# Eight output transposes moved out of the Newton iterations, and mean corrections put ahead of the last covariance

### What does this kernel compute?

```python
x = x + deform_conv_bn_relu_pointwise(_gn(x))       # gives x1
x = x + attention(_gn(x))                           # 32 groups of 2 channels

def attention(x):                                   # per image
    xc  = x - x.mean(axis=-1, keepdims=True)
    cov = einsum('bcm,bdm->bcd', xc, xc) / M        # 64 x 64
    Y, Z = cov / trace(cov), I
    for i in range(5):                              # Newton-Schulz square root
        T = 0.5 * (3 * I - Z @ Y)
        Y_new = Y @ T
        if i < 4: Z = T @ Z
        Y = Y_new
    v = (Y * sqrt(trace(cov))).mean(axis=1)
    hidden = relu(w1 @ v + b1)
    a = sigmoid(w2 @ hidden + b2)
    return a[:, :, None, None] * x
```

### What does the change do?

On TensorE the sums for the means come ahead of the last group of `x1_t`, and the corrections for the means ahead of the covariance of the last pair; VectorE takes the last sum of the ReLU ahead of its last copy. Six of the eight transposed pieces stand in the group norm's chain, with a filler matmul (`stay_busy(1, 2)`: one 128x128 f32 product whose result nobody reads) behind each two of them; the other two come behind the last round and behind the product with the pooled vector. ScalarE copies the first two pieces ahead of the square root, the next two behind it, two in rounds 1 and 2, and two ahead of the hidden layer.

```diff
@@ ScalarE
+            for j in range(2):
+                copy_natural(j)
             act.wait_ge(gn2_vps, 1)
             nc.scalar.activation(sd3[:], pstat[:, 48:48 + T], ACT.Sqrt, bias=eps[:], scale=0.5).then_inc(gn2_sd, 1)
-            for j in range(5):
+            for j in range(2, 4):
                 copy_natural(j)
...
-                if k < 3:
-                    copy_natural(5 + k)
+                if k in (1, 2):
+                    copy_natural(3 + k)
+            for j in range(6, B):
+                copy_natural(j)
             act.wait_ge(hid_ps, 1)
@@ TensorE
             finish_group(4)
-            finish_group(5)
-            covariance(2)
             pe.wait_ge(wst_ok, 1)
             pe.wait_ge(rs_ok, T)
...
             last.then_inc(sums_ps, 1)
-            covariance(3)
+            finish_group(5)
+            covariance(2)
             pe.wait_ge(mc_ok, 1)
             mm(pstat[:, 56:56 + T], pairm[:], mc[:], start=True, stop=True).then_inc(gm_ps, 1)
             for t in range(T):
-                last = remove_means(t)
-            last.then_inc(cov_ps, 1)
+                remove_means(t)
+            covariance(3).then_inc(cov_ps, 1)
             natural(0)
             natural(1)
+            stay_busy(1, 2)
             pe.wait_ge(gn2_q, 1)
             mm(pstat[:, 48:48 + T], pairm[:], q3[:], start=True, stop=True).then_inc(gn2_vps, 1)
             natural(2)
+            natural(3)
+            stay_busy(1, 2)
             pe.wait_ge(rhs3_ok, 1)
             mm(ps[:, 3, 0:T * C + T], blockones[:], rhs3[:], start=True, stop=True).then_inc(row_ps, 1)
-            natural(3)
             natural(4)
+            natural(5)
+            stay_busy(1, 2)
...
-                if k < 3:
-                    natural(5 + k)
+            natural(6)
             pe.wait_ge(t_ok, 2 * ITERS)
...
             last.then_inc(vec_ps, 1)
+            natural(7)
             pe.wait_ge(vec_ok, 1)
@@ VectorE
             relu_sums(2)
+            relu_sums(3)
             copy_group(4)
-            relu_sums(3)
```

More of the change, by code:

```diff
@@ L755, in covariance @@
                             m = xt[:, 3 * t + k, hh, C * par:C * par + C]
-                            mm(pcov[C * par:C * par + C, t], m, m, start=(t == 0 and k == 0 and hh == 0), stop=False)
+                            last = mm(pcov[C * par:C * par + C, t], m, m, start=(t == 0 and k == 0 and hh == 0),
+                                      stop=(t == T - 1 and k == 2 and hh == 1))
+                return last
             def remove_means(t):
@@ L761, in remove_means @@
                 for par in range(2):
-                    last = mm(pcov[C * par:C * par + C, t], sapart[:, 2 * t + par], srn[:], start=False, stop=(t == T - 1))
-                return last
+                    mm(pcov[C * par:C * par + C, t], sapart[:, 2 * t + par], srn[:], start=False, stop=False)
             def natural(j):
```

### What did one profiled run look like?

The page is one execution under the profiler, slowest core; times in us unless marked ns, Lnnn a source line. Parts: engine busy times, 40 slices in busy tenths (PEclk is TensorE's granted clock), DMA queues, the critical chain, the costliest instruction groups (busy, mean ns, idle before and its releaser), DMA issues.

```text
span 104.0 us, 2280 instructions
## 1 busy us (share of the span) xinstructions
PE 84.8 (82%) x851; PEld 58.7 (56%) x851; DVE 76.8 (74%) x247; ACT 61.0 (59%) x123; POOL 19.3 (19%) x43
## 2 busy tenths in 40 slices
PE   5997999999999999999506997769996599996100
PEld 4785644545555555447303997669985477884100
DVE  6659679399999999999999985999166472333410
ACT  2245575989998998768795905193220466351530
POOL 7956990000000000000007780000000000000000
PEclk9999999999999999999995579999999655589955
DMA  2683635998887955931100500000000000000065
GB/s 66 177 321 86 168 81 116 238 217 247 205 192 183 197 161 131 257 117 55 59 3 0 154 7 0 0 0 0 0 6 3 0 0 6 0 0 0 0 261 193
DMA packets 5483, 10.16 MB, mean 98 GB/s; under 512 B 1217, under 2 KB 2273, under 8 KB 5473
## 3 DMA queue, kind: packets, MB, share of 16 engines
q1 hardware_dynamic: 4784, 9.29, 32.5%
q0 software_dynamic: 528, 0.45, 1.7%
q10 hardware_dynamic: 160, 0.30, 0.9%
HBM read 1.92 MB, written 5.14 MB: 68 GB/s over the span
## 4 chain that ended last, share of the span: by engine, by line
PE 62%; DVE 14%; ACT 7%; POOL 6%; issue 5%; ACTq 1%; POOLq 0%; DVEq 0%
PE ps L679 37%; PE ps L722 6%; PE ps L811 5%; PE ps L652 4%; PE ps L771 3%; PE ps L756 3%; POOL slot_map L428 2%; ACT L609 1%; PE ps L801 1%; POOL slot_offset L432 1%; ACT relu_out L592 1%; ACT result L631 1%; DVE result L1102 1%; DVE first_slot_weights L1096 1%; ACTq L52 1%
## 5 line engine op out<-in xcount | busy, mean ns | idle before, releaser
L679 PE MATMUL ps<-gmap,w_off_taps 128*64 128x288 f32 (+1 forms) x384 | 38.3, 414 | 0.8 <-DVE w_off_taps L918 0.8
L679 PEld LDWEIGHTS ps<-gmap,w_off_taps 128*64 128x64 f32 (+1 forms) x384 | 19.8, 133 | 18.6 <-issue 6.1
L428 POOL DMA_INDIRECT slot_map<-gmap_scratch,gather_rows x1 | 2.4, 2352 | 39.4 <-DVE gather_rows L997 39.4
L492 ACT COPY rows_at_x<-x_differences 128x864 f32<-128x864 f32 x8 | 7.4, 920 | 3.9 <-DVE x_differences L926 2.1
L949 DVE COPY_PREDICATED rows_at_x<-positive_offsets,x_differences 128x864 f32<-128x864 int32 x8 | 9.2, 1151 | 0.2 <-ACT positive_offsets L503 0.2
L713 PE MATMUL ps<-ident,x_pairs 128*96 128x128 f32 x48 | 7.6, 334 | 0.0
L713 PEld LDWEIGHTS ps<-ident,x_pairs 128*96 128x96 f32 x48 | 7.3, 211 | 0.6 <-issue 0.4
L485 ACT ACTIVATE gmap<-x_pairs,gn_shift,gn_rstd 64x576 f32<-64x576 f32 x8 | 7.0, 874 | 0.5 <-DVE gn_shift L908 0.4
L503 ACT ACTIVATE positive_offsets<-ps 128x576 f32<-128x576 f32 x8 | 5.2, 652 | 3.3 <-PE ps L679 3.0
L517 ACT ACTIVATE abs_offsets<-offsets 128x576 f32<-128x576 f32 x8 | 6.6, 824 | 0.4 <-DVE row_difference L953 0.2
L722 PE MATMUL ps<-w_pw_blocks,relu_out 128*96 128x128 f32 x48 | 6.0, 277 | 0.9 <-ACT relu_out L592 0.9
(11 more groups left out here) (195 smaller groups left out, 159.0 us busy)
## 6 DMA issues: line engine op xcount, KB each, us to landing
offset_scratch<-offsets SPq DMA_DIRECT2D x8, 288.0 KB, 3.3
hmap<-gmap SPq DMA_DIRECT2D x16, 98.0 KB, 2.5
gmap_scratch<-gmap SPq DMA_DIRECT2D x8, 196.0 KB, 3.2
gmap<-gmap SPq DMA_DIRECT2D x7, 189.0 KB, 2.9
x_pairs<-in_x_dram SPq DMA_DIRECT2D x4, 288.0 KB, 3.2
out_dram<-result SPq DMA_DIRECT2D x4, 288.0 KB, 2.6
w_off_natural<-in_L_conv_w_off_dram ACTq DMA_DIRECT2D x2, 144.0 KB, 3.6
w_natural<-in_L_conv_w_dram POOLq DMA_DIRECT2D x4, 2.0 KB, 2.4
```

Of the source, the lines that this page charges most:

```text
L492: nc.scalar.copy(rows3(hrow[:, par]), windows(dx[:, par, 0:HH, 0:W], 3, MC - 1)).then_inc(left_ok, 1)
L679: return mm(ps[out, 2 * par + chunk, 0:Q], wt[rows, slot, out], conv_window(gmap[rows, b], at, NP), start=start, stop=stop)
```

### How long did it take before?

| | us |
|---|---|
| measured, median of 3 runs (lowest, highest) | 108.56 (107.42, 109.17) |
| the profiled execution's own time | 105.87 |
| its span | 104.0 |
| PE busy, share of the span | 84.8, 82% |
| DVE busy | 76.8, 74% |
| ACT busy | 61.0, 59% |
| PE idle ahead of the group mean's matmul (L791) at 78.39 | 0.29 |
| one ACT copy of a transposed piece (L601) | 0.404 |
| ACT table load (L609), from 85.06 | 1.28 |
| ACT copy behind it (L612), from 86.36 | 0.27 |
| mean granted TensorE clock | 0.891 |

### What was expected?

One dependent chain, priced largely by TensorE's granted clock, was taken to set the end. Savings of 0.3, 0.6 and 2.2 us less 0.2 us made 2.9, cut to 2.4 us: 106.2 us predicted, range 104.6 to 108.2.

### Did it help?

Faster: a run takes 3.1% less time than it did.

| | before | after |
|---|---|---|
| measured, median of 10 runs each (lowest, highest), us | 107.50 (105.82, 109.64) | 102.86 (102.20, 103.44) |
| the profiled execution's own time, us | 105.87 | 103.77 |
| its span, us | 104.0 | 100.7 |
| its mean granted TensorE clock | 0.891 | 0.938 |

The ratio of after to before is 0.9687, 95% interval 0.9637 to 0.9738: faster by 3.1%. The ratio leaves out executions more than 1.5% above the fastest of their kernel; the kernel before had several of these, so the two medians stand further apart (102.86 / 107.50 = 0.957). The times of the two profiled executions differ by 2.1 us and their spans by 3.3: a launch also takes time outside its span, 1.9 us in the one before and 3.1 us in the one after (1.8 to 3.1 us over the executions of the kernel after).

A forecast was written before the change was run, and what follows sets the result against it.

The forecast's parts named there:

- Filling the holes of the group norm's chain holds the clock: Group norm: transposes and three fillers in its holes were expected to keep TensorE's clock at the upper level, 2.4 GHz.
- A loop with less work may lose the clock midway: Newton rounds: with less TensorE work the clock might fall midway, so 2.4 us was taken as the saving.
- the sum of 2.9 us: Whole chain: the saving expected with the clock held, from covariance hole, row matmul and Newton part, less the tail's copy.
- A Newton part at the upper clock takes 8.1 us: Newton part: four rounds of 1.9 us plus 0.4 us for extra copies, 2.2 us less than 10.3 us.
- the first round's extra copies: First Newton round: copies priced at 0.4 us on top of four rounds of 1.9 us.
- The hole closed ahead of the covariance gives 0.3 us: Ahead of the covariance: closing a TensorE hole of 0.29 us was to save 0.3 us.
- the row matmul 0.6: Matmul over the rows: about half its 1.24 us was to go at the upper clock, saving 0.6 us.
- The last copy ahead of the hidden layer costs 0.2 us: Behind the loop: the last piece's copy, 0.4 us, ahead of the hidden layer was to cost about 0.2 us.
- The way to a slower kernel: Rounds and tail: clock falls, never rises, pieces and fillers delay short matmuls; 109.3 us; chance 0.09 of over 2% slower.
- The level of the kernel before: Whole kernel: the starting time from which the forecast took its saving, 108.56 us, the median of three runs.

### Why the prediction missed

The direction was right and so was the main mechanism, a clock that holds; the size was not. The forecast was 106.2 us (104.6 to 108.2), the measured time is 102.86. Two steps failed. The saving was put at 2.4 us, and the spans of the traces differ by 3.3. And this saving, read in an execution of 105.87 us, was taken off a median of 108.56 us, which stands for longer executions that the change shortens by more: 105.87 - 3.3 would have been 102.6.

**The main cause of the measured gain is that TensorE's granted clock no longer falls in the group norm's chain.** Before, it was at the lower level (1.2 GHz) from 81.4 to 91.7 us; after, it stayed at the upper one (2.4 GHz) to the end of the matmuls. Newton part of the profiled executions, in us (a trio is one transposed piece of three products):

| | three trios of transposes in the rounds | none in the rounds |
|---|---|---|
| clock falls ahead of the rounds | 10.29 (kernel before) | 8.98 (trios left out, nothing else) |
| clock holds | 8.02 (transposes in their old places, five fillers in the chain, new order ahead of the covariance) | 7.49 (the change) |

Down the left column, with the transposes left in place, the held clock alone gives 2.27 of the 2.80 us, and the new order ahead of the covariance has no part in it, since with that order alone the Newton part took 10.29 us too. The matmul over the rows, 1.24 us before and 0.71 after, 0.70 with the transposes left in place, gives 0.53 us more by the same clock: together 2.8 of the 3.3 us. Along the upper row, the emptied loop gives 1.31 us while the clock is low (part of it is the clock's, which rose at 90.7 us there and at 91.7 before), and along the lower one only 0.53 once it holds, of which about 0.1 is the earlier table load on ScalarE. The whole kernel says the same. With five fillers added to the kernel before and nothing moved it took 103.33 us, a ratio of 0.9747 (0.9714 to 0.9780), though one of its five executions lost the clock and had a span of 106.1 us. With the same fillers and the new order ahead of the covariance it took 103.31 us, 0.9692 (0.9546 to 0.9837), and its spans of 100.9 to 101.3 us lie beside the change's 100.3 to 101.3. With the trios left out of the loop and no fillers it took 104.75 us, 0.9898 (0.9838 to 0.9959).

- *Filling the holes of the group norm's chain holds the clock.* Right in the trace and, by their mean clocks of 0.916 to 0.961, in the other executions of the kernel after; the fillers are needed for it: without the three of them, the transposes alone let the clock fall at 81.9 us, and the kernel took 103.76 us (0.9811 instead of 0.9687).
- *A loop with less work may lose the clock midway, so the sum of 2.9 us was cut to 2.4.* This step failed. TensorE was busy 6.58 of the 7.49 us of the Newton part, its idle pieces lay between groups of products, and the clock stayed at 1.00 to its end. It held as well at 6.66 busy of 8.02 us. The cut was not taken from a row; the last round before, with no trio in it, already spoke against it, at the upper level with TensorE busy 1.40 of 1.95 us (windows of the kernel before, PE alone):

```profile
93.00:94.95 1.95, 1.40 (x36) 1.00 0.00 0
```

- *A Newton part at the upper clock takes 8.1 us.* It took 7.49: this term was mis-sized by 0.6. The forecast priced all four rounds by the last one before, 1.92 us, the only one at the upper clock, and added 0.4 us for the first round's extra copies. The first round took 1.95 us, so next to nothing of the 0.4 was left: the table load began 0.58 us ahead of the Newton part (83.49 and 84.07 us; before, 0.41 us behind its start) and ScalarE then waited for TensorE, not TensorE for it. And the product behind the last round waits for both halves of the update, while a round in the middle starts on the first half as soon as that is ready. So the middle rounds took 1.67 and 1.69 us. The last took 2.18 from the start of its first half, since the second half started 0.52 us behind it (89.38 and 89.90 us) and the end waits for both. With the old order ahead of the covariance, where the clock was back at the upper level for the last three rounds and both halves ran in one piece, they took 1.67, 1.69 and 1.92 us.
- *The hole closed ahead of the covariance gives 0.3 us, the row matmul 0.6.* The row matmul gave 1.24 - 0.71 = 0.53. The new order ahead of the covariance gave about half of its 0.3: from the first ReLU output (L592) to the diagonal products took 79.43 - 67.57 = 11.86 us before and 79.37 - 67.67 = 11.70 after. With that order alone the span was 103.8 instead of 104.0.
- *The last copy ahead of the hidden layer costs 0.2 us.* It cost 0.06.
- *The way to a slower kernel: the clock falls all the same and, without transposes in the rounds, never rises again.* The rise doesn't hang on the transposes: with them left out it rose at 90.7 us, and in one execution with them in the rounds, and fillers added, it stayed low to the end of the matmuls.
- *The level of the kernel before.* The forecast subtracted from 108.56, the median of three runs; over ten runs it was 107.50. The saving measured in the spans is 3.3 us (the Newton part starts 0.58 us earlier and is 2.80 shorter, the tail is 0.06 longer), and 107.50 - 3.3 = 104.2 still is above 102.86. The rest is in the executions that no profile of before shows: beside the experiments the kernel before had spans from 103.8 us at a mean clock of 0.891 to 106.2 at 0.847, and the profiled one, 104.0, is among the best. The kernel after had spans of 100.3 to 101.3. A fall that doesn't come saves most in the executions in which it cost most: in one execution of the kernel before with fillers added, where the clock fell at 80.2 us and never rose again, the Newton part took 11.29 us, against 8.02 where it held behind the same fillers. That the long executions of the kernel before are of this kind is an inference from their mean clock, since none of them was traced.

The Trainium skill, page "TensorE: Matmul & The Clock Gate", section "What's actually happening", says that the gate has two levels, and that the activity window runs free of the kernel's start, so that the point at which one kernel changes level varies from run to run. The runs here agree: the same kernel before had mean clocks from 0.846 to 0.892, and the kernel with fillers added and nothing moved held the clock, by its mean, in four executions and lost it in a fifth. That the place of the window is behind this spread is shown by no run. By that rule a single trace is one draw, and a gain read from it is short of the median's wherever the draw was a good one.

What stays open: how much of the gain is due to the new order ahead of the covariance. With the old order ahead of the covariance and the rest of the change the kernel took 103.63 us (0.9748, 0.9707 to 0.9790), and in its profiled execution the clock fell at 79.8 us. The two kernels with all fillers in the chain and the new order ahead of the covariance had 16 executions with mean clocks of 0.916 to 0.961, the two with all fillers and the old order 9 with 0.846 to 0.957. This speaks for the short stretch at 78.0 to 78.5 us, busy 0.21 of 0.50 us, as a cause of early falls (it is 0.29 us of idling ahead of the group mean's matmul, which the new order closes), but a few executions don't show it.

### What carries over to other kernels?

In a chain of short dependent steps read the granted clock of each stretch before pricing it: here holes of 0.3 and 0.5 us between 78 and 81 us were followed by ten microseconds at half the clock (81.4 to 91.7 us), and three matmuls whose result nobody reads were worth 1.2% of the time. Work that can go anywhere belongs in the holes ahead of the dense stretch, but count first what taking it out of the loop is worth at the clock that will then be granted (0.18 us a trio here at the upper level, not the 0.47 to 0.74 us that its matmuls took). Subtract a saving from the execution in which it was read, and look at the spans and mean clocks of the others before moving it to the median. And price a repeated round by its distance from start to start, not by the last one, whose end waits for more.

### What did the runs show that was not expected?

- The clock fell although TensorE was never idle for more than 0.53 us at once in the stretch ahead of the fall: 2.43 busy of 3.40 us, from the windows of the kernel before:

```profile
78.00:81.40 3.40, 2.43 (x33) 1.00 0.01 2
```

  The Trainium skill, page "TensorE: Matmul & The Clock Gate", section "HAM oscillation — how this bites in real kernels", tells of a clock lost to long waits between bursts of matmuls; here it fell behind short ones.
- No single figure of these traces tells when it falls. With the old order ahead of the covariance and the rest of the change it fell at 79.8 us, though TensorE had been idle since 76 us only for the 0.29 us ahead of the group mean's matmul. In the kernel after it held over an idle piece of 0.56 us ahead of the row matmul at 82.25 us, and through the tail from 91.56 to 94.88 us with TensorE busy 1.61 of 3.32 us. So what holds it is shown here by adding and leaving out the fillers, and not by a rule.
- Once low, it stayed low for long although TensorE was busy most of the time: 6.8 to 6.9 us in the kernel after without fillers (81.9 to 88.8, busy 6.59) and with the old order ahead of the covariance (79.8 to 86.6, busy 6.76), 10.2 to 10.3 us in the kernel before (81.4 to 91.7, busy 9.05) and in that with the emptied loop (80.5 to 90.7, busy 8.95), and from 80.2 us to the end of the matmuls in the traced execution of the kernel before with five fillers.
- At the upper level it held over the Newton rounds at 83 to 88% busy (6.66 of 8.02, 6.58 of 7.49 us), and with the old order ahead of the covariance over its last rounds, with an idle piece of 0.16 us ahead of each group of products.
- With transposes in the loop and the clock held, a trio of 0.47 us lengthened a middle round by only 0.17 us (1.85 us instead of 1.67 to 1.69): it filled the time in which the first product of the next round waits for VectorE's update.
